# Attention stage over four tiles at a time in fixed slots, with experts and weighted sums in 512-column work

### What does this kernel compute?

```python
def _L0_attn_ref(x, Wqkv, bqkv, Wo, bo):      # HEADS = 16, hd = 8
    qkv = x @ Wqkv.T + bqkv
    qkv = qkv.reshape(B, H, S, 3 * hd)
    q, k, v = jnp.split(qkv, 3, axis=-1)
    scores = jnp.einsum('bhsd,bhtd->bhst', q, k) * (1.0 / math.sqrt(hd))
    attn = jax.nn.softmax(scores, axis=-1)
    vals = jnp.einsum('bhst,bhtd->bhsd', attn, v)
    vals = vals.reshape(B, S, D)
    return vals @ Wo.T + bo

def _L0_ffn_ref(u, centroids, expert_biases, Wr, br, Ws, bs):   # TOP_K = 2, N_s = 2
    raw_scores = jnp.einsum('bsd,ed->bse', u, centroids)
    s = jax.nn.softmax(raw_scores + expert_biases, axis=-1)
    topk_vals, topk_idx = jax.lax.top_k(s, TOP_K)
    g_topk = jnp.sum(jax.nn.one_hot(topk_idx, N_r, dtype=s.dtype) * topk_vals[..., None], axis=-2)
    xe = jnp.einsum('bsd,eod->bseo', u, Wr) + br
    routed = jnp.einsum('bse,bseo->bso', g_topk, xe)
    shared = (jnp.einsum('bsd,eod->bso', u, Ws) + jnp.sum(bs, axis=0)) / N_s
    return u + routed + shared

xn = _layernorm(x, axis=-1)
s = _L0_attn_ref(xn, ...)
g = _silu(_L0_ffn_ref(xn, ...))
x = x + s * g
... layer 1, in the same shape, follows
```

### What does the change do?

Layer 0 is rewritten as one unrolled plan of slots. A window of 64 slots serves one sequence (four tiles); each slot has one MX and one EX matmul, the EX of a unit 26 slots behind its MX, and every other operation has a fixed slot. Query and key rows are projected channel-major for 512 tokens at once, split by GpSimd and brought into place by DMAs (rows 0 to 47 for MX, 64 to 114 for EX); QT and KT for MX and the weights of EX are read with a stride of four elements. The gates are stored to DRAM and loaded back broadcast over the partitions; GpSimd multiplies the input of each expert by its gate (16 multiplications of 128x512 a window), and TensorE adds the experts up in PSUM, channel-major, as two matmuls of 64 partitions x 512 columns each. The silu of the gate branch is written with a tanh. A weighted sum is done as two blocks of 256 queries in neighbouring slots, the first at slot 3 of 4 and the second at slot 0 of the next 4. The copies out of PSUM and the final transposes take 512 columns at once.

```diff
+NROW = 48
+NTOP = 24
+NBOTTOM = 7
 HALF = P // 2
-SROW = 48
-AROW = SROW + 3
+NMROW = HALF + NROW
+AROW = NMROW + 3
+RING = 3
+PAIR = 2 * P
+WIN = 64
+UNITS = TILES * NU
+LAGX = 26
+LAGV = 31
+NX = NE0 + 2
+LXP = (1, 5, 9, 13, 17, 18, 21, 25, 29, 33, 34, 37, 41, 45, 49, 50, 53, 57)
+LXG = tuple(LXP[e + 1] - 4 for e in range(NE0))
+V_AT = (9, 10, 12, 13)
...
+        SLOTS = range(-WIN, WIN * B + 48)
+
...
+        def woven(m, r0, r1, r, c):
+            return m[r0:r1, r, :].rearrange("p (c j x) -> p c j x", c=2, j=NJ)[:, c, :, :]
+
+        def plain(m, r0, r1, r):
+            return m[r0:r1, r, :].rearrange("p (j x) -> p j x", j=NJ)
+
...
+            def top_rows(pr, side, order):
+                r = pr % RING
+                wait(sp, split_step, 11 * (pr // 2) + (4, 11)[side])
+                for c in range(2):
+                    x0 = PAIR * (pr % 2) + P * c
+                    for n, part in enumerate(order):
+                        sp.dma_start(woven((QT, KT)[side], HD * n, HD * n + HD, r, c),
+                                     parts[:, side, part, x0:x0 + P]).then_inc(top_loaded[r], 16)
+
+            def query_rows(pr):
+                r, x0 = pr % RING, PAIR * (pr % 2)
+                if pr >= RING:
+                    sp.wait_ge(ex_psum, 2 * NU * (pr - 2))
+                top_rows(pr, 0, (0, 0, 1, 0, 1, 2))
+                sp.wait_ge(split_step, 11 * (pr // 2) + 7)
+                for n, part in enumerate((0, 0, 1, 0, 1, 2)):
+                    sp.dma_start(plain(QT, HALF + HD * n, HALF + HD * n + HD, r),
+                                 qparts[:, part, x0:x0 + PAIR]).then_inc(bottom_loaded[r], 16)
+
+            def key_rows(pr):
+                top_rows(pr, 1, (0, 1, 0, 2, 1, 0))
+
+            def key_copy(pr):
+                r = pr % RING
+                sp.wait_ge(top_loaded[r], NTOP * 16 * (pr // RING + 1))
+                sp.dma_start(KT[HALF:NMROW, r, :], KT[0:NROW, r, :]).then_inc(bottom_loaded[r], 16)
+
...
+                sp.dma_start(xg[n % 3][:, :, :],
+                             gate_dram[K % 2, 2 * i:2 * i + 2, :].rearrange("e s -> (e s)").partition_broadcast(P))\
+                    .then_inc(gate_loaded[n % 3], 16)
+
...
+            def split(K, side, step):
+                n = 11 * K + (0, 7)[side] + step
+                f, (h, m, lo) = qs[side], (parts[:, side, part, :] for part in range(3))
+                if step == 0:
+                    pool.wait_ge(ms_emptied, filled(("q", "k")[side], K))
+                    if K:
+                        for pr in (2 * K - 2, 2 * K - 1):
+                            pool.wait_ge(top_loaded[pr % RING], NTOP * 16 * (pr // RING + 1))
+                            if side == 0:
+                                pool.wait_ge(bottom_loaded[pr % RING], NBOTTOM * 16 * (pr // RING + 1))
+                    pool.tensor_copy(h, f[:, :]).then_inc(split_step, 1)
+                elif step == 1:
+                    pool.wait_ge(split_step, n)
+                    pool.tensor_tensor(f[:, :], f[:, :], h, ALU.subtract).then_inc(split_step, 1)
+                elif step == 2:
+                    pool.wait_ge(split_step, n)
+                    pool.tensor_copy(m, f[:, :]).then_inc(split_step, 1)
+                else:
+                    pool.wait_ge(split_step, n)
+                    pool.tensor_tensor(lo, f[:, :], m, ALU.subtract).then_inc(split_step, 1)
+
+            def unweave(K, part):
+                pool.wait_ge(split_step, 11 * K + 4)
+                pool.tensor_copy(qparts[:, part, :].rearrange("p (t h s) -> p t h s", t=TPB, h=NH),
+                                 parts[:, 0, part, :].rearrange("p (t s h) -> p t h s", t=TPB, h=NH)).then_inc(split_step, 1)
+
...
+            def gated_input(K, e):
+                n = 8 * K + e // 2
+                if e % 2 == 0:
+                    pool.wait_ge(gate_loaded[n % 3], 16 * (n // 3 + 1))
+                x = xg[n % 3][:, e % 2, :]
+                pool.tensor_tensor(x, x, xnT[K % 2][:, :], ALU.mult).then_inc(xg_ready, 1)
+
...
-                def max_unit(u):
-                    h, c = u // NC, u % NC
-                    if u < 2:
-                        wait(pe, mx_done, it * NU - NU - 2 + u + 1)
-                    else:
-                        pe.wait_ge(mx_done, it * NU - NU + u - 1)
-                    pe.matmul(MX[u % 2][:, :], QT[HALF * q:HALF * q + SROW, h, P * c:P * c + P],
-                              KT[HALF * q:HALF * q + SROW, h, :],
-                              start=True, stop=True).then_inc(mx_psum, 1)
-
-                def exp_unit(u):
-                    c, h = u // NH, u % NH
-                    if u >= 2:
-                        pe.wait_ge(e_ready, it * NU - 2 * NU + u - 1)
-                    pe.matmul(EX[u % 2][:, :], KT[HALF * p:HALF * p + AROW, h, P * c:P * c + P],
-                              QT[HALF * p:HALF * p + AROW, h, :],
-                              start=True, stop=True).then_inc(ex_psum, 1)
-
-                def av(c, half):
-                    if half == 0:
-                        pe.wait_ge(e_ready, it * NU - 2 * NU + NH * c + NH)
-                    w = SEQ // 2
-                    for h in range(NH):
-                        mm = pe.matmul(AV[BLK * h:BLK * h + BLK, w * half:w * half + w], vp[p][:, c, h, :],
-                                       E[:, c % 2, h, w * half:w * half + w],
-                                       start=(c == 0 and half == 0), stop=(c == NC - 1), skip_group_check=True)
-                    if half:
-                        mm.then_inc(av_psum, 1)
-
...
-                def experts(f, n, half):
-
-                    if half == 0 and n == 0:
-                        wait(pe, ff_used, f * NFF)
-                        if do_max:
-                            pe.wait_ge(nmT_ready, it)
-                    elif half == 0 and n == 1:
-                        if do_out:
-                            pe.wait_ge(out_step, (it - 3) * OUT + 1)
-                    elif half == 0:
-                        pe.wait_ge(ff_used, f * NFF + (4 if n == 2 else 12))
-                    x = xnT[q if n else p]
-                    e = 4 * n + 2 * half
-                    mm = pe.matmul((FF, AV, FF, FF)[n][:, 2 * D * half:2 * D * half + 2 * D], x[:, :],
-                                   w_r[:, e:e + 2, :].rearrange("p e o -> p (e o)"), start=True, stop=True)
-                    if half:
-                        mm.then_inc(ff_psum, 1)
-
...
+            def head(m, r0, r1, t, h):
+                return woven(m, r0, r1, t // 2 % RING, t % 2).rearrange("p j (s h) -> p (j s) h", h=NH)[:, :, h]
+
+            def max_unit(n):
+                t, u = divmod(n, NU)
+                h, c = divmod(u, NC)
+                if n % (2 * NU) == 0:
+                    loaded(top_loaded, t, NTOP)
+                wait(pe, mx_done, n - 1)
+                pe.matmul(MX[n % 2][:, :], head(QT, 0, NROW, t, h)[:, P * c:P * c + P], head(KT, 0, NROW, t, h),
+                          start=True, stop=True).then_inc(mx_psum, 1)
+
+            def exp_unit(n):
+                t, u = divmod(n, NU)
+                c, h = divmod(u, NH)
+                if n % (2 * NU) == 0:
+                    loaded(bottom_loaded, t, NBOTTOM)
+                if u == 0:
+                    pe.wait_ge(nm_rows, NH * 16 * (t + 1))
+                wait(pe, e_ready, n - 1)
+                x0 = P * (t % 2) + BLK * h
+                pe.matmul(EX[n % 2][:, :], head(KT, HALF, AROW, t, h)[:, P * c:P * c + P],
+                          plain(QT, HALF, AROW, t // 2 % RING)[:, :, x0:x0 + BLK],
+                          start=True, stop=True).then_inc(ex_psum, 1)
+
+            def expert(K, i):
+                if i == 0:
+                    wait(pe, ff_taken, 2 * K)
+                    pe.wait_ge(ms_emptied, filled("xT", K))
+                    w, x = w_sh[:, :], xnT[K % 2][:, :]
+                elif i <= NE0:
+                    pe.wait_ge(xg_ready, NE0 * K + i)
+                    w, x = w_r[:, i - 1, :], xg[(8 * K + (i - 1) // 2) % 3][:, (i - 1) % 2, :]
+                else:
+                    pe.matmul(FA[:, :], b_r64[:, :], gT[K % 2][:, :], start=False, stop=True).then_inc(ff_psum, 1)
+                    return
+                pe.matmul(FA[:, :], w[0:HALF], x[0:HALF], start=(i == 0), stop=False)
+                pe.matmul(FB[:, :], w[HALF:P], x[HALF:P], start=(i == 0), stop=(i == NE0)).then_inc(ff_psum, 1)
+
+            def weighted(a, half):
+                t, c = divmod(a, NC)
+                q0, q1 = SEQ // 2 * half, SEQ // 2 * half + SEQ // 2
+                if half == 0:
+                    pe.wait_ge(e_ready, NH * a + NH)
+                    if c == 0:
+                        pe.wait_ge(vp_ready, t + 1)
+                        wait(pe, ot_step, 2 * t - 1)
+                for h in range(NH):
+                    mm = pe.matmul(AV[BLK * h:BLK * h + BLK, q0:q1], vp[:, t % TPB, c, h, :], E[:, c % 2, h, q0:q1],
```

(191 more changed lines are left out.)

597 lines of the change are left out of this document (222 added, 375 removed).

### What does the profiler show before the change?

One profiled execution on the slowest core, in us unless ns is written; L12 is line 12 of the kernel. 1 busy time (PEld: TensorE's weight loads), 2 busy tenths in 40 slices (PEclk: granted clock), 3 DMA queues, 4 the chain that ended last, 5 costly groups with the idle time before them and its releaser, 6 DMA issues.

```text
span 1128.0 us, 26971 instructions
## 1 busy us (share of the span) xinstructions
PE 928.8 (82%) x8234; PEld 527.3 (47%) x8234; DVE 831.8 (74%) x1823; ACT 730.5 (65%) x1791; POOL 557.5 (49%) x983
## 2 busy tenths in 40 slices
PE   0799999999999999999999998593477646888891
PEld 0344444444444444444444442281355434777681
DVE  5558888888888888888888885449889925444337
ACT  1258888878888788887888886343266543666452
POOL 3346646566465664656646562168336673122132
PEclk9969999999999999999999997567788967999996
DMA  7800000000000000000000000100000287788332
GB/s 211 134 1 2 2 1 1 0 1 0 0 1 0 1 0 0 1 0 1 0 0 1 0 1 1 11 0 0 1 1 0 69 223 186 206 245 235 97 94 74
DMA packets 82889, 51.00 MB, mean 45 GB/s; under 512 B 14601, under 2 KB 78242, under 8 KB 82722
## 3 DMA queue, kind: packets, MB, share of 16 engines
q1 hardware_dynamic: 80802, 46.30, 16.0%
q0 software_dynamic: 2048, 4.21, 1.0%
HBM read 39.26 MB, written 10.85 MB: 44 GB/s over the span
## 4 chain that ended last, share of the span: by engine, by line
PE 45%; DVE 21%; issue 14%; ACT 7%; DMA 6%; POOL 4%; DVEq 2%; SPq 1%; ACTq 0%; POOLq 0%
PE MX L796 9%; PE AV L813 7%; PE FF L832 6%; DMA Tt<-k_scratch 4%; DVE xn L1590 4%; POOL xs_scratch L745 3%; DVE nmax L1598 2%; ACT gsc L1199 2%; ACT E L1237 2%; PE EX L804 2%; PE AV L832 2%; DVE U L1784 2%; PE MA L852 2%; PE MX L1095 2%; PE MB L864 1%
## 5 line engine op out<-in xcount | busy, mean ns | idle before, releaser
L1598 DVE TENSOR_REDUCE nmax<-MX 128x1 f32<-128x512 f32 x512 | 343.0, 677 | 64.2 <-PE MX L796 59.3
L1237 ACT ACTIVATE E<-EX 128x512 f32<-128x512 f32 x512 | 300.6, 612 | 102.3 <-PE EX L804 100.3
L796 PE MATMUL MX<-KT,QT 48*128 48x512 bf16 x512 | 195.9, 393 | 11.6 <-DVE nmax L1598 5.4
L804 PE MATMUL EX<-QT,KT 51*128 51x512 bf16 x512 | 197.6, 396 | 3.3 <-DMA QT<-nmT 2.5
L622 POOL TENSOR_TENSOR gsc<-gsc 128x128 f32<-128x128 f32 (+3 forms) x160 | 172.2, 1076 | 10.0
L813 PE MATMUL AV<-E,vp 128*32 128x256 f32 x2048 | 161.3, 399 | 5.4 <-ACT E L1237 1.4
L832 PE MATMUL FF<-w_r,xnT 128*128 128x256 f32 x384 | 128.6, 431 | 0.0
L1199 ACT ACTIVATE gsc<-FF,g 128x128 f32<-128x128 f32 x384 | 109.4, 372 | 11.8 <-PE FF L832 11.7
L796 PEld LDWEIGHTS MX<-KT,QT 48*128 48x128 bf16 x512 | 47.4, 93 | 131.4 <-issue 74.0
L654 POOL CAST nm<-nmax 128x16 bf16<-128x16 f32 x32 | 6.3, 198 | 204.8 <-DVE nmax L1598 204.8
L994 PE MATMUL MX<-w_cv,hR 128*128 128x256 f32 x192 | 55.2, 430 | 39.3 <-DVE vgb L1780 39.2
(11 more groups left out here) (291 smaller groups left out, 1971.2 us busy)
## 6 DMA issues: line engine op xcount, KB each, us to landing
Tt<-k_scratch SPq DMA_DIRECT2D x16, 1024.0 KB, 8.6
eab<-ea_scratch SPq DMA_DIRECT2D x16, 512.0 KB
x_all<-in_x SPq DMA_DIRECT2D x4, 512.0 KB, 5.7
xs_scratch<-zeros SPq DMA_DIRECT2D x1, 2048.0 KB, 17.8
moe_scratch<-zeros SPq DMA_DIRECT2D x1, 2048.0 KB, 22.1
route_buf<-xs_scratch SPq DMA_DIRECT2D x8, 256.0 KB
U<-moe_scratch SPq DMA_DIRECT2D x8, 256.0 KB, 5.2
out<-fin SPq DMA_DIRECT2D x8, 256.0 KB, 2.3
```

Source lines behind the costliest of these rows:

```text
L796: pe.matmul(MX[u % 2][:, :], QT[HALF * q:HALF * q + SROW, h, P * c:P * c + P], KT[HALF * q:HALF * q + SROW, h, :], start=True, stop=True). ...
L804: pe.matmul(EX[u % 2][:, :], KT[HALF * p:HALF * p + AROW, h, P * c:P * c + P], QT[HALF * p:HALF * p + AROW, h, :], start=True, stop=True). ...
L1237: act.activation(E[:, c % 2, h, :], EX[u % 2][:, :], ACT.Exp, scale=float(HD) ** -0.5).then_inc(e_ready, 1)
L1598: dve.tensor_reduce(nmax[:, u:u + 1], MX[u % 2][:, :], AX.X, ALU.max, negate=True).then_inc(mx_done, 1)
```

### How fast was the old version?

| | |
|---|---|
| median of 3 runs | 1123.49 us (1122.5 to 1124.11) |
| the profiled execution | 1129.87 us, its span 1128.0 us |
| mean granted clock of TensorE | 0.913 |
| busy in the span: PE / PE weight loads | 928.8 (82%) / 527.3 (47%) |
| busy in the span: VectorE (DVE) / ScalarE (ACT) / GpSimd (POOL) | 831.8 (74%) / 730.5 (65%) / 557.5 (49%) |

### What did the forecast say?

TensorE was taken to bound: about 70 us of work plus 2.5 of waits make a 72.5 us window, saving 64 us in all; with 22 us for start and tail, 1123 - 64 + 22 = 1081 us, range 1035 to 1135.

### Did it help?

Run time went up by 14.3%.

The changed kernel takes 1283.34 us (median of 4 runs, 1277.99 to 1285.25) against 1122.99 us before in the same measurement: 1.143 times the old time, 95% interval 1.138 to 1.149. The forecast was 1081 us.

What follows compares the result with a forecast made beforehand.

Steps and rivals of the forecast that it cites:

- 2.5 us of waits a window: Layer 0, each window: TensorE waits, for GpSimd's work crowded around the splits, were charged 2.5 us on top of about 70.
- MX and EX run at the same time, 0.32 us for the pair: Layer 0, each slot: the two score matmuls overlap and cost 0.32 us together, so 64 pairs make 20.5 us a window.
- 64 were forecast: Layer 0, all eight windows: 72.5 us each, 8 us less a window and 64 us less in all than before.
- The sum of TensorE's work: Layer 0, each window: score pairs, weighted sums, experts and remaining work were to take about 70 us of TensorE.
- the weighted sums: Layer 0, each window: 32 blocks at 0.57 us on TensorE make 18.2 us.
- the experts: Layer 0, each window: 18 expert slots at 1.05 us on TensorE make 18.9 us.
- values, projections and transposes: Layer 0, each window: this remaining TensorE work was put at 12 us.
- An expert slot: Layer 0: one expert's two half-height matmuls, running side by side, were put at 1.05 us on TensorE.
- The strongest way to a slower kernel: Layer 0 experts: half-height fp32 matmuls run serially, 0.85 us more per slot, 122 us, about 1200 us; slower overall had chance 0.19.
- a longer start and tail: Before the first MX (splits, row DMAs of a whole sequence) and in the last 48 slots: 22 us more for both.

### Why was the forecast wrong: a price that was left out, DMA issue in program order, and a matmul that did not keep its price?

In this part, MX is the score matmul whose rows' maxima VectorE takes, EX the score matmul for the exponentials, and a window the work on one sequence, four tiles in 64 slots.

**The main cause.** The change replaced 16 TensorE transposes and four copies a tile by 62 row DMAs (two copies of key rows counted) for each window, all issued by SyncE, one every 0.66 us. Up to 30 of them, and a copy that waits for their landing, stand in program order ahead of the four small DMAs that bring the row maxima, without which EX can't start. In one window those 31 took from 453.98 to 477.7 us, the maxima had been ready at 466.0 us, and TensorE idled 8.8 us for them. It idled 5.1 us more in the same window, where the maxima's DMAs were issued 4.5 us late and then took 4.9 us to land behind row and gate transfers, against 1.2 us in the first case; over the stage it was 95 us. With the row DMAs left out after the third pair of tiles the kernel took 1170.45 instead of 1283.34 us, and a window 78.3 instead of 95.2 us. The step of the forecast that failed is its 2.5 us of waits a window: it knew of the row DMAs only at the start of the stage and gave them no price in a window.

**The step "MX and EX run at the same time, 0.32 us for the pair" failed.** It was read from a kernel in which both matmuls stream contiguous columns. Now MX streams every fourth element of KT, and took 0.617 instead of about 0.39 us on average; the pair holds TensorE 0.55 us. With MX reading contiguous columns it was back at 0.416 us. The description of the change named the stride, and the forecast gave it no price. What it costs depends on the other cause: 39.5 us while the wait for the maxima sets the pace, 86 us (1170.45 to 1084.53) once it does not. The Trainium skill, SBUF — State Buffer, section "Door 1: The DMA port swizzle", says that SBUF has 16-byte lines, that at least two hits in a line are needed for full bandwidth, and gives 8 bf16 elements as how far one can stride for free. Elements 8 bytes apart, as here, are a stride of 4 and give two hits. By that rule MX should have kept its 0.39 us; the run shows 0.62 us at a distance of 8 bytes, so the measurement decides against it for this operand.

**Together.** The two are no sum of separate prices: leaving out the row DMAs alone gives back 113 us, the contiguous read alone 39.5 us, both together 199 us, since the shorter MX only lengthened the wait for the maxima (95.0 to 135.9 us) while the row DMAs stood ahead.

**The forecast's 1081 us and the 1084.5 us of the kernel without both causes agree by luck.** Two misses cancel. Between the profiled executions (spans of 1077.4 and 1128.0 us), eight windows of 66.2 us gave back 114 us where 64 were forecast. The first MX came 46 us later, and the rest of the stage was 23 us longer, 18 of them in the first window, whose row DMAs are still there; that is 69 us where 22 were forecast. Layer 1, unchanged, was 5 us shorter in this execution.

**The sum of TensorE's work was otherwise sound, and too high.** Forecast were 70 us of work and 2.5 us of waits a window; without the two causes it was 66.2 us with 62 us in flight and 4 us idle. Counted from each instruction's start to the next in the window from 241.1 to 307.2 us of that kernel, the pairs of MX and EX took 19.3 us (20.5 forecast), the weighted sums 18.5 (18.2), the experts 15.5 (18.9) and values, projections and transposes 8.7 (12). An expert slot was forecast at 1.05 us and measured at 0.87 us.

**The strongest way to a slower kernel was named wrongly.** It was to be that the two half-height fp32 matmuls of an expert run one after the other, with about 1200 us. They do run side by side: four instructions of 0.59 to 0.61 us in 0.87 us. The time left the forecast range on the side that this rival was to cover, by another mechanism.

**The start was sized too low.** Forecast were 22 us for a longer start and tail. The first MX came 46 us later (89.4 against 43.4 us), and the tail was 9.5 us shorter, so 36.5 us. Of the start, 14 us came from order alone: with the loads of x ahead of the memsets' wait and the constants made ahead of the first normalisation, the first MX came at 75.4 us and the kernel took 18.6 us less. The longest piece of what stays is again DMA issue: 30 row DMAs from 63.9 to 87.5 us, with TensorE idle 21.6 us for them.

**The clock made the stalls somewhat dearer.** The granted clock of TensorE was 1.00 between 86 and 670 us before, and 0.89 between 178 and 663 us after. It fell with idle time: it was 0.71 in the stretch of 9 us in which TensorE had nearly no work, and 0.85 in the 17 us behind it, where a block of the weighted sum took 1.08 instead of 0.64 us. With the row DMAs left out it was 0.97, and with contiguous MX too 0.99 to 1.00. Most of the loss is idle time all the same: TensorE was idle 15.3 us in a window of 95.8 us of the changed kernel, and 1.7 us in one of 79.2 us without the row DMAs. Of the 16.6 us between these two, 13.6 are idle time and about 3 are slower work.

**What stays open.** Leaving out the row DMAs takes away their issue and their traffic at once. Issuing only the maxima's DMAs from ScalarE kept the traffic and removed the wait of EX for them, which shows that the wait needs their late place in the order; it gave back 54 us, of which the 3.1 us a tile that ScalarE then spent on issuing took its part. How the 37 us of the second kind of wait divide into late issue and slow landing is not shown. A plan in which the maxima's DMAs go ahead on SyncE itself was not tried.

### What carries over to other kernels?

Price a DMA not only by its bytes and its landing but by its issue, here mostly 0.6 to 0.8 us of the issuing engine's sequencer for each row or maxima DMA, and read off what stands behind it in that engine's program order: a small DMA that gates the bound engine must not follow a batch of large ones, and moving it to a compute engine's queue can move the stall there (EX waited 32.6 us for ScalarE after the move). Take a matmul's price only from one with the same access pattern of the moving operand. When two causes overlap, remove both before judging the rest of a plan: only with both gone did a window fall to 66.2 us, 14 us under the 80.5 us of the kernel before.

### What did the runs show of the hardware?

A bf16 matmul of 48 rows whose 512 moving columns lie 8 bytes apart (MX, the score matmul for the maxima) took 0.617 us on average against 0.416 us with contiguous ones. Strided weights did not slow EX, the score matmul for the exponentials (0.39 us before, 0.40 us after, in undisturbed slots), whose moving operand is contiguous in pieces of 32 elements. EX runs on the other partitions at the same time and kept its speed while MX was slow, so the loss is the strided matmul's own.

A DMA of query or key rows (8 partitions, 32 or 64 KB) held the issuing sequencer 0.61 us, one of the maxima (3 KB) 0.71 us on SyncE and 0.74 us on ScalarE, as medians. The four small DMAs of the maxima landed 1.1 us after their last issue where the transfers ahead of them were through, and 4.9 us after it behind 18 row DMAs and two loads of 512 KB.

Two fp32 matmuls of 64 partitions and 512 columns on the two halves of the array overlapped fully at full clock (0.87 us for four instructions of 0.59 to 0.61 us). The Trainium skill, TensorEngine Tiling (Array Packing), section "Gotcha 1: PSUM Pressure", says that different row tiles write to different PSUM banks, as FF and MA do here; the trace agrees in that such a pair overlaps, and no run put both into one bank.
